# A four-layer graph network on one core: the count-building stage in runs of one to three blocks, its field work cut into pieces, its search in two parts

### Which function is being tuned?

```python
_o = jnp.argsort(dst, stable=True); src, dst = src[_o], dst[_o]
# L0: weighted sum over the edges
support = x @ weight
out = segment_sum(support[src] * edge_weight[:, None], dst) + bias
# L1: mean of the neighbours
out = relu(h @ W_self.T + b_self + (segment_sum(h[src], dst) / deg) @ W_nei.T + b_nei)
# L2: mean of the neighbours, then two dense layers
h = relu(agg @ W_l + x @ W_r + b_l); h = relu(h @ Wm1 + bm1); out = h @ Wm2 + bm2
# L3: attention; softmax over the edges of a node, then residual, norm and elu
e = exp(leaky_relu(s_src[src] + s_dst[dst]) - max)
h_prime = segment_sum(e[:, None] * h[dst], src) / rowsum + input
...
x = layernorm(x + L0(x)); x = layernorm(x + L1(x)); x = layernorm(x + L2(x)); x = layernorm(x + L3(x))
```

### Which lines change?

- Blocks are built in ten runs of 1, 2, 3, 3, 3, 3, 3, 3, 2 and 2 blocks in place of twelve pairs and a single one. The products of a run go into one accumulation, so there are 70 additions to `aggT` in place of 91. A third `wblk` and two more strips (in `x` and `xT`) hold the third block; so `x` is loaded late, once its strip has been turned, and turned in the last three units. The field work keeps buffers in the space of `src_i` and `w_e`, which are loaded after the last unit.
- The field work of tiles 1 and 2 is split over units 0 and 1. That of each later pair of tiles is cut into four pieces, one per unit, put just before the units that need the tiles. The windows of later tiles lie in a ring of eight.
- The search has two parts. The thresholds of tiles 0 to 3 come first; the field work, the keys and the hots of tile 0 are put amid the search of the other tiles. The partition index comes from a GpSimd iota in place of a store to DRAM and a load back. One activation ahead of the search loads ScalarE's table. The search uses two pairs of PSUM banks in place of three.
- The inverse degrees are worked out and stored near the end of the stage. `flags`, which sets the branch flag that all engines read, moves from unit 17 to behind the last addition.

```diff
-    SLABS = 4
-    SC = UC // SLABS
+    SC = 8
+    SLABS = UC // SC
+    UB = DB // (GD * UC)
+    UT = TG // UC
...
-        wblk = [[tile([DB, QW]) for _ in range(2)] for _ in range(2)]
+        wblk = [[tile([DB, QW]) for _ in range(3)] for _ in range(2)]
         xd = tile([128, NB, D])
-        strip = [[x3[:, :, 0:DB], yT[0:P, :].rearrange("p (h l) -> p h l", l=DB)],
-                 [hidden[0:P, k, :].rearrange("p (h l) -> p h l", l=DB) for k in range(2)]]
+        as_strip = lambda t: t[0:P, :].rearrange("p (h l) -> p h l", l=DB)
+        strip = [[x3[:, :, 0:DB], as_strip(yT), x[:, :, 0:DB]],
+                 [as_strip(hidden[:, 0, :]), as_strip(hidden[:, 1, :]), as_strip(xT)]]
...
-        EARLY = 5
-        win_all = [both_halves[:, 0:EARLY * WW], normT[:, 0:(NT - EARLY) * WW]]
+        EARLY, RING = 3, 8
+
 
         def windows(t0, t1):
-            k = int(t0 >= EARLY)
-            o = EARLY * k
-            return win_all[k][:, (t0 - o) * WW:(t1 - o) * WW].bitcast(I32).rearrange("p (e f) -> p e f", f=WORDS)
+            of, o = (both_halves, t0) if t0 < EARLY else (normT, (t0 - EARLY) % RING)
+            assert t1 <= EARLY or o + t1 - t0 <= RING
+            return of[:, o * WW:(o + t1 - t0) * WW].bitcast(I32).rearrange("p (e f) -> p e f", f=WORDS)
...
-        PAIRS = NB // 2
-
-        def units_of(p):
-            return range(4 * p, min(UNITS, 4 * p + 4))
-
-        def blocks_of(p):
-            return range(2 * p, min(NB, 2 * p + 2))
+        RUNS = [1, 2, 3, 3, 3, 3, 3, 3, 2, 2]
+        assert sum(RUNS) == NB
+        BLOCKS_OF = [list(range(sum(RUNS[:g]), sum(RUNS[:g + 1]))) for g in range(len(RUNS))]
+        RUN_OF = {b: (g, i) for g, bs in enumerate(BLOCKS_OF) for i, b in enumerate(bs)}
+        LAST_RUN = len(RUNS) - 1
+
+        def units_of(g):
+            return range(UB * BLOCKS_OF[g][0], min(UNITS, UB * (BLOCKS_OF[g][-1] + 1)))
+
+        def strip_of(b):
+            g, i = RUN_OF[b]
+            return strip[g % 2][i]
...
-        def pair_steps(p):
-
-            m = len(blocks_of(p))
+        def run_steps(g):
+
             steps = []
             for k in range(NQ):
-                steps += [("turn", 2 * p + i, k) for i in range(m)]
+                steps += [("turn", b, k) for b in BLOCKS_OF[g]]
                 if k:
-                    steps.append(("product", p, k - 1))
-            return steps + [("product", p, NQ - 1)]
+                    steps.append(("product", g, k - 1))
+            return steps + [("product", g, NQ - 1)]
...
-        for t0, t1 in BATCHES[1:]:
-            for t in range(t0, t1):
-                AFTER[t0 - 1, 2].append(("window", t, 0))
+
+
+        PIECES = 4
+        BATCH_AT = {0: (1, (0, 1)), 1: (1, (2, 3))}
+        for n in range(2, len(BATCHES)):
+            for piece in range(PIECES):
+                BATCH_AT[UT * BATCHES[n][0] - UT // 2 - PIECES + piece] = (n, (piece,))
+        for u, (n, pieces) in BATCH_AT.items():
+            if PIECES - 1 in pieces:
+                for t in range(*BATCHES[n]):
+                    AFTER[u, SLABS - 1].append(("window", t, 0))
         for k in range(NQ):
-            AFTER[NT + 4 + k, 1].append(("xturn", k, 0))
-        AFTER[NT + 2, 0].append(("flag", 0, 0))
-        for p in range(PAIRS):
-            slots = [(u, s) for u in units_of(p + 1) for s in range(SLABS)]
-            steps = pair_steps(p)
+            AFTER[UNITS - 3 + k // 3, k % 3].append(("xturn", k, 0))
+        DEGREES_AT, FLAGS_AT = UNITS - UT // 2 - 1, UNITS - 1
+        AFTER[DEGREES_AT + 1, 0].append(("flag", 0, 0))
+        assert max(BATCH_AT) < DEGREES_AT
+        for g in range(LAST_RUN):
+            slots = [(u, s) for u in units_of(g + 1) for s in range(SLABS)]
+            steps = run_steps(g)
             for n, step in enumerate(steps):
                 AFTER[slots[n * len(slots) // len(steps)]].append(step)
+        SEARCHED = (0, 4, NT)
+        TURN_AFTER = 8
...
+        XSTRIP = max(g for g in range(len(RUNS)) if RUNS[g] == 3 and g % 2 == 0)
+        PRODUCTS = NQ * (LAST_RUN + 1)
...
-            sp.wait_ge(row_ready, 1)
-            sp.dma_start(index_dram.rearrange("(a n) -> a n", a=1), iota32[0:1, :]).then_inc(index_stored, 16)
-            sp.wait_ge(index_stored, 16)
-            sp.dma_start(pidx[:, 0:1], index_dram.rearrange("(p k) -> p k", k=1)).then_inc(index_loaded, 16)
...
-                if b % 2 == 0 and b // 2 < XPARTS:
-                    h = slice(b // 2 * H // XPARTS, (b // 2 + 1) * H // XPARTS)
-                    sp.dma_start(x[:, h, :], x_in.rearrange("(h p) d -> p h d", p=P)[:, h, :]).then_inc(x_loaded, 16)
...
+                if b == BLOCKS_OF[XSTRIP + 2][0]:
+                    sp.wait_ge(side_mm, SIDE["turn", BLOCKS_OF[XSTRIP][-1], NQ - 1] + 1)
+                    for p0, p1 in ((0, 112), (112, P)):
+                        sp.dma_start(x[p0:p1, :, :], x_in.rearrange("(h p) d -> p h d", p=P)[p0:p1, :, :]).then_inc(x_loaded, 16)
...
-                if b == NB // 2 + 2:
+                if b == NB - 2:
...
+            sp.dma_start(src_i, src.rearrange("(p c) -> p c", p=P)).then_inc(edges_loaded, 16)
+            sp.dma_start(w_e, edge_weight.rearrange("(p c) -> p c", p=P)).then_inc(edges_loaded, 16)
...
+            nc.gpsimd.iota(pidx[:, 0:1], [[0, 1]], base=0, channel_multiplier=1,
+                           allow_small_or_imprecise_dtypes=True).then_inc(index_ready, 1)
             for t in range(NT):
                 pool.wait_ge(starts_ready, t + 1 if t < EARLY else NT)
+                wait(pool, win_ready, t - RING + 1 if t >= EARLY + RING else 0)
...
-            pe.wait_ge(search_ready, 1)
-            for t in range(NT):
-                nc.tensor.matmul(acc[:, 6, t:t + 1], row_past[:, t * TG:(t + 1) * TG], rows16[:], start=True, stop=True)
-            for t in range(NT):
-                wait(pe, counted, t - 2)
-                at_ = row_at[:, t * TG:(t + 1) * TG]
-                for k in range(2):
-                    last = nc.tensor.matmul(acc[:, 2 * (t % 3) + k, 0:EC // 2], at_, plane[:, k * (EC // 2):(k + 1) * (EC // 2)],
-                                            start=True, stop=True)
-                last.then_inc(found, 1)
-            pe.wait_ge(counted, NT)
-            pe.wait_ge(starts_ready, NT)
...
+            for t in range(NT):
+                if t in SEARCHED:
+                    n = SEARCHED.index(t)
+                    pe.wait_ge(search_ready, n + 1)
+                    for k in range(t, SEARCHED[n + 1]):
+                        nc.tensor.matmul(acc[:, 6 + n, k:k + 1], row_past[:, k * TG:(k + 1) * TG], rows16[:], start=True, stop=True)
+                wait(pe, counted, t - 1)
+                at_ = row_at[:, t * TG:(t + 1) * TG]
+                for k in range(2):
+                    last = nc.tensor.matmul(acc[:, 2 * (t % 2) + k, 0:EC // 2], at_, plane[:, k * (EC // 2):(k + 1) * (EC // 2)],
+                                            start=True, stop=True)
+                last.then_inc(found, 1)
+                if t == TURN_AFTER + 1:
+                    pe.wait_ge(ident_ready, 1)
+                    side(("window", 0, 0))
+            pe.wait_ge(counted, NT)
...
+                    pe.wait_ge(starts_ready, NT)
+                pe.wait_ge(side_out, SIDE["turn", BLOCKS_OF[p][-1], k] + 1)
                 wait(pe, prod_added, n - 1)
-                bs = blocks_of(p)
+                bs = BLOCKS_OF[p]
...
-            pe.wait_ge(ident_ready, 1)
-            side(("window", 0, 0))
...
+            act.wait_ge(sign_table, 1)
+            nc.scalar.activation(small[:, 63:64], eps[:], ACT.Sign)
+            act.wait_ge(columns_ready, 1)
+            for t in range(NT):
+                act.wait_ge(found, t + 1)
+                wait(act, counted, t - 1)
+                nc.scalar.activation(unread[t % 2].rearrange("p (a c) -> p a c", a=2), acc[:, 2 * (t % 2):2 * (t % 2) + 2, 0:EC // 2],
+                                     ACT.Sign, scale=-1.0, bias=cols[:, 1, t:t + 1],
+                                     accum_out=cols[:, 2, t:t + 1]).then_inc(counted, 1)
+                if t == TURN_AFTER:
+                    side(("window", 0, 0))
...
-                if u % 4 == 0 and u >= 8:
-                    act.wait_ge(side_mm, SIDE["turn", 2 * (u // 4) - 3, NQ - 1] + 1)
+                g, i = RUN_OF[b]
+                if u == units_of(g)[0] and g > 1:
+                    act.wait_ge(side_mm, SIDE["turn", BLOCKS_OF[g - 2][-1], NQ - 1] + 1)
...
-            link(nc.vector.tensor_scalar(row_past, thr_row[0:P, :], edge_f[:, 0:1], None, ALU.is_gt))
-            nc.vector.scalar_tensor_tensor(out=row_at, in0=thr_row[0:P, :], scalar=edge_f[:, 1:2], in1=row_past,
-                                           op0=ALU.is_gt, op1=ALU.subtract).then_inc(search_ready, 1)
-            dve.wait_ge(index_loaded, 16)
+            def thresholds(n):
+                c = slice(SEARCHED[n] * TG, SEARCHED[n + 1] * TG)
```

(151 more changed lines are left out.)

17 lines of the change are left out of this document (5 added, 12 removed).

### Where does the old version spend its time?

How to read it: one execution, slowest core, us unless ns; L and a number is a source line. 1 busy time by engine, 2 the same in 40 slices (tenths; PEclk the granted TensorE clock), 3 DMA queues, 4 the chain that set the end, 5 groups by cost and what they waited for, 6 DMA issues and landing times.

```text
span 968.4 us, 18841 instructions
## 1 busy us (share of the span) xinstructions
PE 846.9 (87%) x7450; PEld 611.8 (63%) x7450; DVE 675.3 (70%) x1163; ACT 439.1 (45%) x842; POOL 33.9 (4%) x26
## 2 busy tenths in 40 slices
PE   4368889999999999979988999988899999999724
PEld 0355667777777776544444444457699888788624
DVE  4999989888888887382028001263599899799887
ACT  5366667777777776421004001121544354344343
POOL 2300000000000000000000000000100110200000
PEclk9879999999999999989999999997899999999957
DMA  3210111011230000303431340000012111111002
GB/s 126 78 47 19 48 32 49 34 58 52 53 102 19 36 36 36 139 16 132 140 106 49 136 153 26 0 1 0 7 50 55 43 50 51 44 44 49 12 1 67
DMA packets 34904, 53.11 MB, mean 55 GB/s; under 512 B 6150, under 2 KB 23334, under 8 KB 34701
## 3 DMA queue, kind: packets, MB, share of 16 engines
q1 hardware_dynamic: 33869, 49.51, 15.9%
q0 software_dynamic: 832, 2.56, 0.9%
q10 hardware_dynamic: 128, 0.00, 0.0%
HBM read 40.20 MB, written 11.85 MB: 54 GB/s over the span
## 4 chain that ended last, share of the span: by engine, by line
PE 56%; DVE 21%; issue 15%; ACT 6%; POOL 1%; DVEq 1%; ACTq 0%; POOLq 0%
PE acc L787 14%; PE acc L704 14%; PE acc L672 8%; PE acc L802 6%; PE acc L774 5%; DVE arena L1597 3%; DVE yT L1603 3%; PE acc L803 3%; ACT arena L1087 2%; DVE arena L1368 2%; DVE arena L1369 2%; PE acc L665 1%; DVE arena L1362 1%; DVE x L1173 1%; PE acc L855 1%
## 5 line engine op out<-in xcount | busy, mean ns | idle before, releaser
L902 PE MATMUL acc<-arena 128*125 (+2 forms) x1250 | 162.3, 280 | 12.7 <-DVE arena L1597 10.3
L802 PE MATMUL acc<-arena 128*128 128x100 f16 x1568 | 148.1, 212 | 25.3 <-DVE arena L1369 24.9
L902 PEld LDWEIGHTS acc<-arena 128*125 128x125 f32 (+1 forms) x1250 | 144.9, 187 | 26.3 <-issue 18.7
L802 PEld LDWEIGHTS acc<-arena 128*128 128x128 f16 x1568 | 130.1, 101 | 43.4 <-DVE arena L1369 28.9
L787 PE MATMUL acc<-arena 128*128 128x500 f32 (+3 forms) x350 | 154.2, 563 | 0.2 <-ACT arena L1018 0.2
L803 PE MATMUL acc<-arena 128*128 128x50 f16 x1568 | 143.7, 191 | 0.0
L1087 ACT ACTIVATE arena<-aggT,col 128x1000 f32<-128x1000 f32 (+3 forms) x75 | 94.0, 1257 | 97.6 <-DVE arena L1597 97.5
L803 PEld LDWEIGHTS acc<-arena 128*128 128x128 f16 x1568 | 126.0, 99 | 15.3 <-issue 14.1
L704 PE MATMUL acc<-arena 125*128 125x512 fp8e4 (+1 forms) x700 | 133.1, 352 | 0.0
L1597 DVE SCALAR_TENSOR_TENSOR arena<-arena,col,acc 128x750 f32<-128x750 f32 (+3 forms) x100 | 102.3, 1023 | 22.5 <-ACT arena L1087 19.9
L1362 DVE TENSOR_TENSOR arena<-arena 128x4096 f16<-128x4096 f16 x49 | 111.9, 2284 | 0.0
(11 more groups left out here) (244 smaller groups left out, 972.5 us busy)
## 6 DMA issues: line engine op xcount, KB each, us to landing
arena<-counts SPq DMA_DIRECT2D x12, 1600.0 KB, 6.8
counts<-arena SPq DMA_DIRECT2D x25, 400.0 KB, 2.5
arena<-counts SPq DMA_DIRECT2D x50, 128.0 KB, 2.1
arena<-counts SPq DMA_DIRECT2D x25, 144.0 KB, 2.2
x<-in_x SPq DMA_DIRECT2D x5, 312.5 KB
normT<-inverse_degrees SPq DMA_DIRECT2D x1, 1562.5 KB, 6.3
out_x<-x SPq DMA_DIRECT2D x3, 448.0 KB
arena<-counts SPq DMA_DIRECT2D x2, 400.0 KB, 3.1
```

Source lines behind the costliest of these rows:

```text
L802: nc.tensor.matmul(to, lo[:, pr, :, c], key[:, pr, 0:2 * KW, c], start=True, stop=False)
L902: last = nc.tensor.matmul(acc[0:P, a, o * (D + 1):(o + 1) * (D + 1)], e3[ph % 2][0:m, c:c + P], hN[0:m, bass.ds(b, 1), 0:D + 1].rearrange( ...
```

### How fast was the old version?

| | us |
|---|---|
| median of 3 runs | 972.0 (969.33 to 974.15) |
| the profiled execution | 970.17, span 968.4 |
| busy over the whole span | PE 846.9, DVE 675.3, ACT 439.1, POOL 33.9 |
| busy from 0 to 30 | PE 11.6, DVE 15.8, ACT 13.8 |
| busy from 60 to 160 | PE 86.9, DVE 92.6, ACT 65.2 |
| busy from 160 to 360 | PE 196.4, DVE 173.2, ACT 146.9 |
| busy from 380 to 410 | PE 29.1, DVE 9.4, ACT 15.1 |
| last addition to `aggT` in the building stage ends | 413.08 |

### Did it help?

Faster: a run takes 0.97% less time than it did.

The changed kernel takes 962.7 us (median of 6 runs, 958.72 to 964.59) against 971.9 us before. The ratio is 0.9903, with a 95% interval of 0.9875 to 0.993. It is faster by 9.2 us, where 23 were forecast, and lies above the forecast range of 939 to 959 us. They lie 5.6 us apart and not 9.2: the profiled execution of the changed kernel is the slowest of its six.

A forecast was written before the change was run, and what follows sets the result against it. VectorE was taken to bound the building stage to about unit 12, then TensorE: 33 us earlier hots minus 9 is 24, flags give back about 1.5, sum 22 to 24 us. Forecast 949 us, range 939 to 959.

The forecast's parts named there:

- VectorE bounds the first units, so its field work there is on the path: Building stage to about unit 12: less field work and fewer additions bring unit 12's hots from 132.5 to about 99 us.
- the first slab: Start of the building stage: it waits until 32.45 us before the change and was put at about 23 us.
- from unit 12 on TensorE goes as before, with one block more of about 9 us: Building stage from unit 12: TensorE bounds it, with one more block left, about 9 us; 33 minus 9 is 24 us.
- the 21 additions saved pay almost nothing: Later building stage: VectorE stands idle for products, 55.1 us in all, so saving 21 additions there pays almost nothing.
- The way it could end slower: Runs of three, late flags and late x make TensorE wait 5 us or more in six runs: 978 us; slower 0.05.
- the start gives 9 us: Start: tile 0 amid the search, no index round trip and an early table bring the first slab some 9 us earlier.
- the late flags give back 1.5 us: End of the building stage: flags moved behind the last addition give back about 1.5 us of the gain.

### Why was the prediction right on the direction and wrong on the size?

The forecast was 949 us, 23 us faster; measured were 962.7 us, 9.2 us faster, and 971.9 before.

**The main cause.** The gain comes from spreading the field work over later units: with the field work of each two tiles put back in one piece into the first units, the kernel took 976.3 us, 13.6 us more. Putting tile 0 amid the search is worth 5.4 us (968.1 us with it behind the search). The runs of three blocks cost 8.4 us: with pairs of blocks put back alone the kernel took 954.3 us. These parts do not simply add up, but they set the net result: two parts that gain, and one that takes a good part of it back.

**Step: "VectorE bounds the first units, so its field work there is on the path." Right.** The last hots of unit 12 came at 105.1 us in place of 133.4; with the field work back in one piece they came at 127.3. The forecast was 99. Of the 6 us missed, 2.4 are the first slab (forecast at 23, the hots were done at 25.4). The forecast also counted on fewer additions ahead of unit 12, thanks to the short first runs. There were not fewer: VectorE took in 14 products between the first hots and those of unit 12, where it had taken in 12 before. And VectorE took 8.4 us from the hots of unit 0 to those of unit 1, with the residue test of tile 0, the arithmetic of six search results and half of a field batch between them.

**Step: "from unit 12 on TensorE goes as before, with one block more of about 9 us." This is the step that failed.** From unit 12 to the last addition the kernel before took 279.6 us and the changed one 299.5, which is 19.9 more and not 9. The trace splits this into 14.7 us more of busy TensorE (288.2 against 273.5) and 5.2 us more of idle TensorE (11.3 against 6.1).

- The block was priced rightly. With the last two blocks, TensorE goes on from one group of columns to the next in 2.88 us (389.68 to 392.56), and a block has six such groups and a short one: an estimate of about 9.2 us for one block's turns and products.
- The windows of eight tiles are now turned behind unit 12; the forecast left them out, though moving the field work moves its turns too. Such a turn has a record of 0.40 us and the next matmul starts 0.23 us after it does, so the eight are an estimate of 2 to 3 us.
- A lower clock withheld 3.4 us, by the granted clock of 5 us stretches (105 to 110 and 195 to 205 us); before, it was full all the way from unit 12.
- Of the idle time, the waits for ScalarE's copies rose from 0.8 to 4.0 us. Of these, 2.4 stand behind the copies of the turned `x`, whose turns the late load moved into the last units. The waits for hots rose from 4.0 to 5.7 us.

The late load of `x` was not put back alone, so what it costs as a whole is not shown.

**Step: "the 21 additions saved pay almost nothing." VectorE's slack was read rightly, but the runs that save the additions are not free.** They made the kernel slower by 8.4 us. That the threes and not the small first or the longer last run are at fault is shown: one single block followed by twelve pairs took 956.4 us, and runs of 2, 2, six times 3, 2 and 1 took 964.4 us.

How the threes cost this is shown only in part. From 60 to 350 us VectorE waited 32.7 us ahead of its 500-column additions, with pairs 16.6, and it executes its list in order, with the next hots behind the addition. It would be easy to take this wait for the cause, but the traces do not bear that out. TensorE's extra waits for hots stand between 60 us and the hots of unit 12 (7.6 us in the waits that end by 105.20, with pairs 1.8 up to 105), where VectorE is busy for 44.25 of 45 us and waits for a product only 0.4 us. Behind that TensorE waits 5.7 us for hots, with pairs 7.1. What differs in the early stretch is TensorE's other work: the products of a run are spread over the units of the next one, and the first run of three is multiplied only from unit 12 on, so TensorE does three blocks by then, with pairs four. With pairs the hots of unit 12 come 3.4 us later, at 108.5, but the rest of the stage then takes 286.0 us in place of 299.5. The other parts of the cost are waits for ScalarE's copies (4.0 us from 60 us on, with pairs 1.4) and 3.4 us more of withheld clock. Neither the order of the additions, nor that of the copies, nor the spread of the products was changed by itself, so how much each of them carries stays open.

**The way it could end slower** was named as waits of TensorE of 5 us or more in each of six runs of three. Such waits came, but far smaller: from unit 12 to the last addition TensorE was idle for 11.3 us in all. The cost of 8.4 us over all runs stood outside the sum of the forecast and should have stood in it.

**Step: "the start gives 9 us." Mis-sized.** It gave 7.0 at the first hots. The index no longer makes a trip through DRAM, but GpSimd's iota ended only at 8.5 us, and the step that uses the index began at 8.54 us where it had begun at 7.83. The table loaded ahead took 1.28 us off the path, and the first search activation began at 9.21 in place of 10.55 us. That lead was lost at once: VectorE worked out the thresholds of the later tiles (0.51 and 1.42 us, from 9.08) ahead of the first search result, and the gather of tile 0 was issued at 12.48 us, where it had been issued at 12.44. VectorE, waiting for its words, began on them at 15.99. What the start won is that the work of tile 0 ran during the search. The Trainium skill, on its page "ScalarE: Activation LUTs" in the section "What ACT_TABLE_LOAD costs", gives about 1283 ns for the load, which the trace agrees with (1.28 us). It adds a drain of about 1380 ns for a switch to a different set. The traces show none: in the kernel before, the activation began at 10.55 us, right behind the load that ran from 9.26 for 1.28 us, and late in the same kernel an activation from 935.37 for 0.29 us, a load from 935.67 for 1.28 us and the next activation at 936.96 us follow each other without a gap.

**Step: "the late flags give back 1.5 us." Right for the wait.** From the end of the last addition to the first matmul of the next stage it took 0.7 us before (413.08 to 413.79) and 2.1 us after (404.67 to 406.74). But the first six matmuls behind it then took 5.4 us in place of 4.5, at a mean granted clock of 0.59 from 404.67 to 413. So of the 8.4 us won at the last addition, 7.1 were left at the first matmul of the next stage and 6.1 at its first matmul with the counts (425.36 against 431.42). With pairs, where the flags are as late, these six took 4.5 us, so the late flags alone do not bring the lower clock.

### What carries over to other kernels?

Where the bound moves from one engine to another within a stage, moving the first engine's work into the part where it has slack pays, but only a part of it is kept (8.4 of 28.3 us here): add up what the second engine has left to do from the point where the bound changes, with everything that moves there with it. Grouping work into larger lumps saves instructions on an engine with slack, which here bought nothing and cost 8.4 us elsewhere; so price the idle time of the bound engine and its clock, and not the busy time of the saved instruction. When one engine waits longer, look at whether the bound engine waits longer in the same stretch before calling it the cause. When a change has several parts, put each back alone: here one of the three parts put back was worth undoing.

### What did the runs show of the hardware?

A wait of under 2 us for hots was followed by a lower clock. TensorE alone in the changed kernel (us, busy, instructions, granted clock, DMA share, GB/s):

```profile
100.00:105.00 5.00, 3.44 (x40) 1.00 0.00 2
105.00:110.00 5.00, 4.80 (x61) 0.66 0.22 87
190.00:195.00 5.00, 4.25 (x68) 1.00 0.34 111
195.00:200.00 5.00, 3.82 (x39) 0.75 0.00 0
200.00:205.00 5.00, 4.92 (x53) 0.91 0.01 3
```

The two waits ahead of these dips (start of the first matmul behind the wait, its length, [wait <- releaser]):

```profile
105.20 0.22 PE L824 MATMUL acc<-arena 128*128 128x100 f16 x1 [1.76 <-DVE arena L1405]
196.18 0.22 PE L824 MATMUL acc<-arena 128*128 128x100 f16 x1 [1.88 <-DVE arena L1405]
```

In the stretches in which the waits began TensorE was busy for 3.44 and 4.25 of 5 us. A mean of 0.66 is a stretch with part of the time at the lower level of 1.2 GHz. By 5 us stretches each dip withheld 1.7 us of full clock ((1 - 0.66) x 5, and (0.25 + 0.09) x 5). A third dip, from 65 to 75 us (0.78 and 0.88), stands behind a wait of 2.16 us and withheld as much. With pairs the longest wait for hots from 60 us on was 1.3 us, and the clock was 1.00 in every stretch from 60 to 395 us. But the length of one wait does not decide it: in the kernel with six runs of three between the ends of the pairs, TensorE waited 2.31 us until 86.47 and the clock stayed at 1.00. The Trainium skill, on its page "TensorE: Matmul & The Clock Gate" in the section "What's actually happening", says that a gate lowers the clock to 1.2 GHz according to how busy TensorE has recently been; the trace agrees, with these three dips behind idle time.

GpSimd's first instruction of its own list, an iota of 0.14 us with nothing to wait for, has its record at 8.37 us, after 7.93 us that the profile puts down to nothing (issue). In the seven kernels that have it, the record begins at 8.13 to 8.37 us. How long the iota itself ran is not certain, as spans on GpSimd are rough, but its end is borne out: VectorE waited for it and began at 8.54 us. With the round trip through DRAM that it replaced, the same step of VectorE had begun at 7.83 us. Before relying on GpSimd at the head of a kernel, look at when its first instruction is done.
